# Seven shared chunks, a new order on VectorE, and the last group's tail in two halves, in a masked graph-attention kernel

## The chip, the cores and the metric

One core of a Trainium2 chip. The metric is the device time of one execution in microseconds; 308.13 us is the median of three runs of the kernel before (307.49 to 308.25). Engines are named PE (TensorE), DVE (VectorE), ACT (ScalarE), POOL (GpSimd) and SP (SyncE).

## The reference

```python
def reference(x, adj, neigh, Wx1, bx1, Wx2, bx2, Wn1, bn1, Wn2, bn2, Wv, bv, Wfx, bfx):
    h = jnp.maximum(_layernorm(x, axis=-1), 0.0)
    neib_att = jnp.tanh(neigh @ Wn1 + bn1) @ Wn2 + bn2
    value = neigh @ Wv + bv
    x_att = jnp.tanh(h @ Wx1 + bx1) @ Wx2 + bx2
    ws = jax.nn.leaky_relu(jnp.einsum('nh,mh->nm', x_att, neib_att), negative_slope=0.01)
    ws = jax.nn.softmax(jnp.where(adj > 0, ws, -9e15), axis=1)
    return x + jnp.concatenate([h @ Wfx + bfx, ws @ value], axis=1)
```

x and neigh are 4096x256, the hidden width is 32, the output halves are 128 wide. adj is 4096x4096 int32 (64 MB to read), each entry 1 with probability 0.000977: some four neighbours a row.

## The kernel before

**Tiles and groups.** The 4096 rows are 32 tiles of 128, in G=8 groups of R=4 tiles. Row p of group g holds rows 4p to 4p+3 of the group, so a group's tile r is one row of each partition. A table of 4096 rows of 160 floats (value and tanh part) is made first and written to HBM.

**Finding neighbours.** ACT turns an adj tile into bf16 (`read_adj`, L794); PE folds its 4096 columns with eight products against `bitdiag` and one that adds the column's code (`search`, L590, L592); DVE takes maxima (`cells`, four MAX8, L972), sorts them for half a group at a time (`rank`, L985 to L997) and turns them into up to 16 table indices a row (`decode`, ends at L1028).

**Own and extra neighbours.** The first J=3 of each row are gathered by POOL straight to the row's partition (`own`, 12 indirect DMAs a group, L460). Those beyond three are packed: each tile has CH=2 chunks of 128 places, E=8 a group. `place_extra` (PE, L603) sums the counts of the partitions before; `extra_places` (DVE, L1035 to L1045) makes 0/1 matrices `pick` from the start and end of each partition; `pick_extra` (PE, L613) carries query and places to the chunk, `keep_picked` (ACT) copies them, `extra_rows` (ACT, L854, L856) makes the transposed matrices `pickT` with a Square for each chunk and one Relu over all; `extra_index` (DVE, L1053 to L1062) makes the chunk rows' table indices, and POOL gathers one chunk with each of eight indirect DMAs (`others`, L469).

**Softmax and sum.** `own_scores` (DVE, L1067 to L1086) makes the products of queries and gathered rows; `spread_scores` (PE, L623) carries the extra scores back to their rows; `softmax_in` (DVE, L1091 to L1100), `exponentials` (ACT, L860), `softmax_out` (L1105 to L1109); `own_sum` adds twelve weighted rows (L1121); `give_back` (PE, L631) carries weights to the chunks, `weigh_extra` (DVE, L1127 to L1132) weighs them, `mix` (PE, L641) sums them, `result` (L1139) adds, and SP stores the group (L385).

**Order.** It is written out by hand, each engine for itself, in one loop over i from -1 to 7. Iteration i does the softmax side of group i, the places of group i+1 and the search side of group f=i+2. A product of fp32 shows as two instructions. On DVE the order is: `extra_places(i+1)`, `cells`, `own_scores(i)`, `extra_index(i+1)`, `softmax_in(i)`, `cells`, `softmax_out(i)`, `own_sum(i)`, `shifts(i+3)`, `rank(f, 0)`, `decode(f, 0)`, `left_half(f)` (L959), `cells`, `weigh_extra(i)`, `moments`, `cells`, `result(i)`, `rank(f, 1)`, `keep_q(f)`, `decode(f, 1)`. On PE: `place_extra(i+1)`, `search`, `pick_extra(i+1)`, `spread_scores(i)`, `search`, `wide_x(f)`, `give_back(i)`, `search`, `mix(i)`, `turn_tx(f)` (L570), `make_q(f)` (L574, L575), `search`, `turn_x(f+1)` (L537). On ACT: `copy_T(f)`, `read_adj`, `keep_picked(i+1)`, `extra_rows(i+1)`, `exponentials(i)`, `read_adj`, `normalise(f+1)` (L822, waits for `shifts`), `read_adj`, `tanh_hid(f)` (L829), `copy_txT(f)`, `read_adj`. Near the end `keep_warm` (L659) puts products in PE's waits whose result nobody reads. A check at the end counts tiles whose extra rows don't fit their places (`ends`); with any, all engines run a dense path instead of this one.

## Time and profile before

| | |
|---|---|
| median of the runs | 308.13 us (307.49 to 308.25) |
| the profiled execution's own time | 308.61 us |
| its span | 306.9 us |
| granted TensorE clock, mean | 0.844 of full speed |
| PE / PEld busy | 247.9 us (81%) / 167.6 us (55%) |
| DVE busy | 215.4 us (70%) |
| POOL busy | 193.5 us (63%) |
| ACT busy | 181.1 us (59%) |
| DMA | 93.86 MB, mean 306 GB/s |
| chain that ended last | DVE 35%, PE 29%, DMA 11%, ACT 9%, POOL 7% |

Busy shares are means over stages with different limits. PE is TensorE's matmul, PEld its weight load, which overlaps it. A timeline is the list of instructions of one engine in order of time; a run of equal ones is one row with its count. The bracket at the end of a row is the time that the engine stood idle before it and what ended that; without one it didn't wait. The granted clock of a stretch is given as a share of TensorE's 2.4 GHz.

### The profile page before, as it was taken

The numbers are of one execution on the slowest core, as the hardware profiler recorded it, in microseconds if no ns is written. First come the engines' busy times: TensorE is split into PE (matmuls) and PEld (weight loads), VectorE is DVE, ScalarE is ACT, GpSimd is POOL, SyncE is SP. The second block draws the span as 40 slices with busy tenths as digits, with TensorE's granted clock in tenths as the row PEclk, the third lists the DMA queues.
The fourth block names the chain that finished last, engine by engine and source line by source line (L and its number), as shares of the span: only waits on it lengthen the run. The fifth ranks groups of instructions, "written<-read, shape, count | busy, mean of one in ns | idle before, by whom it ended". The sixth has DMA issues, their size and how long they took to land.

```text
span 306.9 us, 4386 instructions
## 1 busy us (share of the span) xinstructions
PE 247.9 (81%) x1274; PEld 167.6 (55%) x1274; DVE 215.4 (70%) x991; ACT 181.1 (59%) x217; POOL 193.5 (63%) x204
## 2 busy tenths in 40 slices
PE   3997667699488969896999988978997897697493
PEld 3994343274136645564655756654674665365272
DVE  3354551874828797869857998889797979866253
ACT  1117657839968775877559859869885970050000
POOL 6365153377756768675675688777778777778300
PEclk9999789758959695969576999699789959979869
DMA  7999999999999998988888899799989931412202
GB/s 281 414 381 405 354 428 395 436 399 407 399 412 414 397 382 338 336 359 316 313 325 307 292 339 383 288 372 363 413 318 324 379 134 41 125 49 48 89 1 77
DMA packets 17437, 93.86 MB, mean 306 GB/s; under 512 B 4480, under 2 KB 6942, under 8 KB 13312
## 3 DMA queue, kind: packets, MB, share of 16 engines
q1 hardware_dynamic: 7632, 77.84, 64.3%
q0 software_dynamic: 7712, 10.69, 11.0%
q10 hardware_dynamic: 2064, 4.99, 4.3%
q8 instruction: 12, 0.20, 0.3%
q14 instruction: 17, 0.14, 0.1%
HBM read 89.12 MB, written 6.82 MB: 313 GB/s over the span
## 4 chain that ended last, share of the span: by engine, by line
DVE 35%; PE 29%; DMA 11%; ACT 9%; POOL 7%; issue 5%; SPq 1%; POOLq 0%; DVEq 0%; ACTq 0%
DMA adjt<-adj 8%; PE psS L592 8%; ACT bitsall L794 7%; PE psO L623 7%; DVE xall L1121 6%; DVE cand L972 5%; PE psO L641 5%; POOL colsall L460 4%; POOL colsall L469 3%; DVE pick L1045 3%; PE psT L537 3%; DVE colsall L1132 2%; DMA table<-bitsall 2%; DVE passed L1041 2%; PE psT L574 1%
## 5 line engine op out<-in xcount | busy, mean ns | idle before, releaser
L460 POOL DMA_INDIRECT colsall<-table,index x96 | 103.4, 1077 | 54.0 <-DVE index L1028 27.3
L794 ACT ACTIVATE bitsall<-adjt 128x4096 bf16<-128x4096 int32 x32 | 115.4, 3607 | 6.3 <-DMA adjt<-adj 6.3
L469 POOL DMA_INDIRECT colsall<-table,xindex x64 | 65.6, 1024 | 24.2 <-issue 17.9
L592 PE MATMUL psS<-bitsall,bitdiag 128*128 128x512 bf16 x256 | 79.3, 466 | 0.0
L592 PEld LDWEIGHTS psS<-bitsall,bitdiag 128*128 128x128 bf16 x256 | 26.2, 113 | 42.9 <-issue 28.4
L972 DVE MAX8 cand<-psS 128x8 f32<-128x128 f32 x128 | 28.2, 281 | 21.7 <-PE psS L592 21.7
L1121 DVE SCALAR_TENSOR_TENSOR xall<-colsall,pnorm,xall 128x128 f32<-128x128 f32 x96 | 26.1, 345 | 0.3
L564 PEld LDWEIGHTS psW<-wide_all,rowsT 128*128 128x128 f32 x128 | 21.1, 215 | 1.9 <-issue 1.3
L564 PE MATMUL psW<-wide_all,rowsT 128*128 128x160 f32 x128 | 22.1, 323 | 0.0
L590 PE MATMUL psS<-colcode,ones 1*128 1x512 f16 x32 | 14.7, 459 | 8.9 <-ACT bitsall L794 8.9
L613 PE MATMUL psE<-pk,pick 128*128 128x47 f32 x128 | 17.4, 305 | 5.5 <-DVE pick L1045 5.5
L613 PEld LDWEIGHTS psE<-pk,pick 128*128 128x128 f32 x128 | 16.7, 209 | 9.3 <-DVE pick L1045 8.9
L822 ACT ACTIVATE hgrp<-xall,shift,rstd 128x256 f32<-128x256 f32 x32 | 16.6, 587 | 4.5 <-DVE shift L952 4.5
L623 PE MATMUL psO<-spread,taball 128*128 128x13 f32 x64 | 12.6, 340 | 6.7 <-DVE spread L1083 6.7
L836 ACT ACTIVATE txT<-psT 128x128 f32<-128x128 f32 x8 | 2.2, 278 | 26.2 <-PE psT L570 26.2
L804 ACT ACTIVATE rowsT<-psT 128x1024 f32<-128x1024 f32 x8 | 8.2, 1025 | 14.8 <-PE psT L537 14.8
L860 ACT ACTIVATE prob<-leak 128x64 f32<-128x64 f32 x8 | 2.0, 254 | 24.9 <-DVE leak L1100 24.9
L623 PEld LDWEIGHTS psO<-spread,taball 128*128 128x128 f32 x64 | 12.2, 292 | 7.5 <-DVE spread L1083 7.5
L631 PEld LDWEIGHTS psO<-pnorm,pick 128*128 128x128 f32 x128 | 15.3, 193 | 1.5 <-DVE pnorm L1109 1.1
L547 PE MATMUL psW<-wide_all,colsall 128*128 128x160 f32 x64 | 11.6, 345 | 5.2 <-DMA colsall<-neighT 5.2
L641 PE MATMUL psO<-colsall,pickT 128*128 128x128 f32 x64 | 8.9, 297 | 7.8 <-DVE colsall L1132 7.8
L659 PE MATMUL psS<-bitsall,bitdiag 128*128 128x512 bf16 x53 | 15.2, 439 | 0.0
(152 smaller groups left out, 426.4 us busy)
## 6 DMA issues: line engine op xcount, KB each, us to landing
adjt<-adj SPq DMA_DIRECT2D x32, 2048.0 KB, 9.6
xall<-x SPq DMA_DIRECT2D x8, 512.0 KB, 13.3
out<-xall SPq DMA_DIRECT2D x8, 512.0 KB, 10.9
colsall<-neighT ACTq DMA_DIRECT2D x4, 512.0 KB, 7.8
colsall<-neighT SPq DMA_DIRECT2D x4, 512.0 KB, 9.2
colsall<-table,index POOLq DMA_INDIRECT x96
colsall<-table,xindex POOLq DMA_INDIRECT x64
table<-bitsall ACTq DMA_DIRECT2D x3, 320.0 KB, 11.8
```

The source lines that it names most:

```text
L460: nc.gpsimd.indirect_dma_start(cols[b][:, r, j, :], None, table[:, :], bass.IndirectOffsetOnAxis(ap=index[g % 2][:, r, j:j + 1], axis=0), ...
L469: nc.gpsimd.indirect_dma_start(cols[b][:, e // CH, J + e % CH, :], None, table[:, :], bass.IndirectOffsetOnAxis(ap=xindex[:, e:e + 1], axi ...
L564: last = nc.tensor.matmul(psW[:, o:o + TW], rowsT[g % 2][:, k, r * P:(r + 1) * P], wide_w["x"][:, k, :], start=False, stop=r % 2 == 1 and ...
L592: last = nc.tensor.matmul(psS[b][:], bitdiag[:, k, :], bits[c][:, k * CELL:(k + 1) * CELL], start=False, stop=k == NK - 1)
L613: last = nc.tensor.matmul(psPick[:, e, :], pick[g % 2][:, r, c * P:(c + 1) * P], pk[:, R * g + r, 0:PKW], start=True, stop=True)
L623: last = nc.tensor.matmul(psSpread[:, e // CH, :], pickT[g % 2][:, e, :], spread[:, e, :], start=e % CH == 0, stop=e % CH == CH - 1)
L631: last = nc.tensor.matmul(psBack[:, e, :], pick[g % 2][:, r, c * P:(c + 1) * P], pnorm[:, r, J:RANKS], start=True, stop=True)
L641: last = nc.tensor.matmul(psMix[:, r, :], pickT[g % 2][:, e, :], cols[b][:, r, J + c, 0:DO], start=c == 0, stop=c == CH - 1)
L794: nc.scalar.activation(bits[t % NB], adjt[t % NA][:], ACT.Relu, accum_out=adjsum[:, t:t + 1]).then_inc(adj_read, 1)
L822: nc.scalar.activation(hgrp[:, r, :], xall[:, t, :], ACT.Relu, scale=rstd[:, t:t + 1], bias=shift[:, t:t + 1]).then_inc(h_ready, 1)
L972: nc.vector.max(cand[:, r, 8 * s:8 * s + 8], psS[t % 2][:, s * w:(s + 1) * w]).then_inc(cells_kept, 1)
L1121: nc.vector.scalar_tensor_tensor(xr, cols[b][:, r, j, 0:DO], pnorm[:, r, j:j + 1], xr, ALU.mult, ALU.add).then_inc(own_added, 1)
```

## The change

**Chunks.** A group's four tiles share E=7 chunks; tile r has W=224 places from place 224r on, so its rows lie in chunks 0-1, 1-3, 3-5 and 5-6. That gives ten pairs of tile and chunk (`PAIRS`). POOL gathers seven chunks instead of eight; pick, spread, give-back and mix on PE have ten products for eight; ACT has ten Squares and a Relu over 1280 columns for 1024. DVE's `passed` and `pick` are 224 wide instead of 256, its chunk operations have seven chunks instead of eight; the starts are copied to `start`, and `PKS` gets the start plus 224r in an instruction of its own. POOL clears three gaps in `pick` at the beginning.

**Order on DVE.** The second `cells` goes ahead of `softmax_in`, `rank(f, 0)` ahead of `softmax_out`, `decode(f, 0)` ahead of `own_sum` (and so of `shifts`), `rank(f, 1)` ahead of `result`.

**The last group.** Its softmax, weighing, mix and store go in two halves of two tiles. The last three gathered chunks have a semaphore of their own; the first half starts with four chunks. Chunk 3 is shared by both halves, and each weighs it into a buffer of its own. Own products, own scores and the check's sums move into iteration 6, ahead of `result(6)`, and so do the first half's extra scores. Most of the `keep_warm` products of the end go. SP stores two halves of 256 KB.

```diff
...
-    CH = 2
-    E = R * CH
+    E = 7
+    W = E * P // R
+    CHUNKS = [(W * r // P, (W * (r + 1) - 1) // P + 1) for r in range(R)]
+    OF = [[r for r in range(R) if CHUNKS[r][0] <= c < CHUNKS[r][1]] for c in range(E)]
+    PAIRS = [(r, c) for c in range(E) for r in OF[c]]
+    NP = len(PAIRS)
+
+    HALF = [range(0, R // 2), range(R // 2, R)]
+    HC = CHUNKS[R // 2 - 1][1]
+    HFROM = [0, E - HC]
...
+    WIN = [0]
+    for r in range(1, R):
+        WIN.append(WIN[-1] + W + max(P * CHUNKS[r - 1][1] - W * r, W * r - P * CHUNKS[r][0]))
+    LP = WIN[-1] + W
+    GAPS = [(WIN[r] + W, WIN[r + 1]) for r in range(R - 1)]
+    PICK = [[WIN[r] - W * r + P * c for c in range(E)] for r in range(R)]
...
-        colsall = sb("colsall", [P, NCB, R, J + CH, TW])
+        colsall = sb("colsall", [P, NCB, R * J + E, TW])
+        cols = [colsall[:, b, 0:R * J].rearrange("p (r j) w -> p r j w", j=J) for b in range(NCB)]
+        chunk = [colsall[:, b, R * J:] for b in range(NCB)]
...
-            for g in range(G):
+            for g in range(G - 1):
                 store(g)
+            for h in range(2):
+                sp.wait_ge(result_ready, G + h)
+                r0, r1 = HALF[h][0], HALF[h][-1] + 1
+                sp.dma_start(out_v[G - 1, :, r0:r1, :], xall[:, R * (G - 1) + r0:R * (G - 1) + r1, :]).then_inc(out_stored, 16)
...
                     for e in range(E):
-                        if g == G - 1 and e == E - 2:
-                            pool.sem_inc(last_rows, 1)
-                        nc.gpsimd.indirect_dma_start(cols[b][:, e // CH, J + e % CH, :], None, table[:, :],
+                        nc.gpsimd.indirect_dma_start(chunk[b][:, e, :], None, table[:, :],
                                                      bass.IndirectOffsetOnAxis(ap=xindex[:, e:e + 1], axis=0),
-                                                     bounds_check=bound, oob_is_err=False).then_inc(xgathered[b], 16)
+                                                     bounds_check=bound, oob_is_err=False
+                                                     ).then_inc(xgathered_late if g == G - 1 and e >= HC else xgathered[b], 16)
...
+            count_up(tileplace[:], R, 0, 0, W)
+            for p0, p1 in GAPS:
+                nc.gpsimd.memset(pickall[:, :, p0:p1], 0.0).then_inc(consts_ready, 1)
...
-                for e in range(E):
-                    r, c = e // CH, e % CH
-                    last = nc.tensor.matmul(psPick[:, e, :], pick[g % 2][:, r, c * P:(c + 1) * P], pk[:, R * g + r, 0:PKW],
-                                            start=True, stop=True)
+                for r, c in PAIRS:
+                    o = PICK[r][c]
+                    last = nc.tensor.matmul(psPick[:, c, :], pick[g % 2][:, o:o + P], pk[:, R * g + r, 0:PKW],
+                                            start=r == OF[c][0], stop=r == OF[c][-1])
...
+            def spread_half(h):
+                g = G - 1
+                pe.wait_ge(spread_ready, G + h)
+                pe.wait_ge(pickT_ready, G)
+                pe.wait_ge(got_ready, G)
+                for r in HALF[h]:
+                    c0, c1 = CHUNKS[r]
+                    for c in range(c0, c1):
+                        last = nc.tensor.matmul(psSpreadL[h][:, r - HALF[h][0], :], pickT[g % 2][:, PAIRS.index((r, c)), :], spread[:, c, :],
+                                                start=c == c0, stop=c == c1 - 1)
+                last.then_inc(spread_made, 1)
...
+            def mix_half(h):
+                g = G - 1
+                pe.wait_ge(xweighted, G + h)
+                pe.wait_ge(result_ready, G - 1)
+                for r in HALF[h]:
+                    c0, c1 = CHUNKS[r]
+                    for c in range(c0, c1):
+                        last = nc.tensor.matmul(psMixL[h][:, r - HALF[h][0], :], pickT[g % 2][:, PAIRS.index((r, c)), :],
+                                                chunk[(g + 1 + h) % NCB][:, c - HFROM[h], 0:DO],
+                                                start=c == c0, stop=c == c1 - 1)
                 last.then_inc(mixed, 1)
...
                 if i == G - 1:
-                    pe.wait_ge(last_rows, 1)
-                    keep_warm(12)
+                    spread_half(0)
+                    check()
+                    keep_warm(2)
+                    spread_half(1)
+                    keep_warm(3)
+                    give_back_half(0)
+                    keep_warm(3)
+                    mix_half(0)
+                    give_back_half(1)
+                    keep_warm(2)
+                    mix_half(1)
+                    break
...
-                if i >= G - 2:
+                if i == G - 2:
                     keep_warm(7)
...
-                    keep_warm(6)
+                if i == G - 2:
+                    keep_warm(4)
...
+                for n, (r, c) in enumerate(PAIRS):
+                    nc.scalar.activation(pickT[b][:, n, :], rowno[:, P * (r % 2):P * (r % 2 + 1)], ACT.Square,
+                                         bias=got[b][:, c, PKR:PKR + 1]).then_inc(away_from, 1)
+                act.wait_ge(away_from, NP * (g + 1))
...
-                if exists(i):
+                if exists(i) and i < G - 1:
                     exponentials(i)
+                if i == G - 1:
+                    for h in range(2):
+                        rs = slice(HALF[h][0], HALF[h][-1] + 1)
+                        act.wait_ge(shifted, G + h)
+                        nc.scalar.activation(prob[:, rs], masked_s[:, rs], ACT.Exp).then_inc(exp_ready, 1)
...
                 if g > 0:
                     dve.wait_ge(pick_ready, R * g)
+                nc.vector.tensor_copy(start[:], psStart).then_inc(start_copied, 1)
+                nc.vector.tensor_tensor(ends[:, tiles(g)], psStart, extra[:], ALU.add).then_inc(ends_ready, 1)
+                nc.vector.tensor_tensor(pk[:, tiles(g), PKS], psStart, tileplace[:], ALU.add).then_inc(start_copied, 1)
+                dve.wait_ge(ends_ready, g + 1)
                 for r in range(R):
                     nc.vector.tensor_scalar(passed[:, r, :], colno[:], ends[:, R * g + r:R * g + r + 1], None,
                                             ALU.is_ge).then_inc(passed_ready, 1)
+                dve.wait_ge(start_copied, 2 * (g + 1))
                 for r in range(R):
                     dve.wait_ge(passed_ready, R * g + r + 1)
-                    nc.vector.scalar_tensor_tensor(pick[b][:, r, :], colno[:], pk[:, R * g + r, PKS:PKS + 1], passed[:, r, :],
+                    nc.vector.scalar_tensor_tensor(pick[b][:, WIN[r]:WIN[r] + W], colno[:], start[:, r:r + 1], passed[:, r, :],
                                                    ALU.is_ge, ALU.subtract).then_inc(pick_ready, 1)
...
+            def own_half():
+                g = G - 1
+                own_products(g)
+                dve.wait_ge(prod_ready, g + 1)
+                nc.vector.tensor_reduce(rawscore[:], prod, AX.X, ALU.add).then_inc(raw_ready, 1)
...
+            def scores_half(h):
+                g = G - 1
+                b = g % NCB
+                cs = slice(0, HC) if h == 0 else slice(HC, E)
+                if h == 0:
+                    dve.wait_ge(xgathered[b], 16 * (E * (g // NCB) + HC))
+                else:
+                    dve.wait_ge(xgathered_late, 16 * (E - HC))
+                nc.vector.tensor_tensor(prodx[:, cs], chunk[b][:, cs, DO:TW], got[g % 2][:, cs, PKQ:PKW], ALU.mult).then_inc(prodx_ready, 1)
+                dve.wait_ge(prodx_ready, G + h)
+                nc.vector.tensor_reduce(xscore[:, cs], prodx[:, cs], AX.X, ALU.add).then_inc(xscore_ready, 1)
+                dve.wait_ge(xscore_ready, G + h)
+                nc.vector.tensor_tensor(spread[:, cs], slot[g % 2][:, cs], xscore[:, cs].unsqueeze(2).to_broadcast([P, cs.stop - cs.start, X]),
+                                        ALU.mult).then_inc(spread_ready, 1)
...
+            def weigh_half(h):
+                g = G - 1
+                b = g % NCB
+                cs = slice(HFROM[h], HFROM[h] + HC)
+                dve.wait_ge(back_made, G + h)
+                if h == 1:
+                    dve.wait_ge(xweighted, G)
+                nc.vector.tensor_tensor(backx[:, cs], psBackL[h], slot[g % 2][:, cs], ALU.mult).then_inc(backx_ready, 1)
+                dve.wait_ge(backx_ready, G + h)
+                nc.vector.tensor_reduce(xprob[:, cs], backx[:, cs], AX.X, ALU.add).then_inc(xprob_ready, 1)
+                dve.wait_ge(xprob_ready, G + h)
+
+                nc.vector.tensor_tensor(chunk[(g + 1 + h) % NCB][:, 0:HC, 0:DO], chunk[b][:, cs, 0:DO],
+                                        xprob[:, cs].unsqueeze(2).to_broadcast([P, HC, DO]), ALU.mult).then_inc(xweighted, 1)
+
+            def result_half(h):
+                g = G - 1
+                r0, n = HALF[h][0], len(HALF[h])
+                dve.wait_ge(mixed, G + h)
+                dve.wait_ge(own_added, sums_by(h, J - 1) + n)
+                xr = xall[:, R * g + r0:R * g + r0 + n, DO:D]
+                nc.vector.tensor_tensor(xr, psMixL[h], xr, ALU.add).then_inc(result_ready, 1)
...
-            for i in range(-1, G):
+            for i in range(-1, G - 1):
                 f = i + 2
                 if exists(i + 1):
                     extra_places(i + 1)
@@ -1211,44 +1389,59 @@
                     own_scores(i)
                 if exists(i + 1):
                     extra_index(i + 1)
+                if exists(f):
+                    cells(R * f + 1)
                 if exists(i):
                     softmax_in(i)
                 if exists(f):
-                    cells(R * f + 1)
+                    rank(f, 0)
                 if exists(i):
                     softmax_out(i)
+                if exists(f):
+                    decode(f, 0)
                 if exists(i):
-                    own_sum(i, range(J if i < G - 1 else J - 1))
+                    own_sum(i, range(J))
                 if exists(i + 3):
                     shifts(i + 3)
                 if exists(f):
-                    if len(PARTS[f]) > 1:
-                        rank(f, 0)
-                        decode(f, 0)
                     left_half(f)
                     cells(R * f + 2)
                 if exists(i):
                     weigh_extra(i)
-                if i == G - 1:
-                    own_sum(i, [J - 1])
-                    dve.wait_ge(check_sum, 1)
-                    nc.vector.tensor_scalar(flag[:], psCheck[0:1, :], 0.0, None, ALU.is_gt).then_inc(flag_ready, 1)
                 if exists(i + 5):
                     moments(i + 5)
                 if exists(f):
                     cells(R * f + 3)
+                if exists(f):
+                    rank(f, len(PARTS[f]) - 1)
+                if i == G - 2:
+                    dve.wait_ge(adj_read, NT)
+                    nc.vector.tensor_tensor(bad[:, 0, :], adjsum[:], count[:], ALU.not_equal).then_inc(check_step, 1)
+                    nc.vector.tensor_scalar(bad[:, 1, :], ends[:], float(W), None, ALU.is_gt).then_inc(check_step, 1)
+                    dve.wait_ge(check_step, 4)
+                    nc.vector.tensor_reduce(badsum[:], bad[:], AX.XY, ALU.add).then_inc(check_step, 2)
+                    own_half()
+                    scores_half(0)
                 if exists(i):
                     result(i)
                 if exists(f):
-                    rank(f, len(PARTS[f]) - 1)
                     keep_q(f)
                     decode(f, len(PARTS[f]) - 1)
-                if i == G - 2:
-                    dve.wait_ge(adj_read, NT)
-                    nc.vector.tensor_tensor(bad[:, 0, :], adjsum[:], count[:], ALU.not_equal).then_inc(check_step, 1)
-                    nc.vector.tensor_scalar(bad[:, 1, :], ends[:], float(CH * P), None, ALU.is_gt).then_inc(check_step, 1)
-                    dve.wait_ge(check_step, 4)
-                    nc.vector.tensor_reduce(badsum[:], bad[:], AX.XY, ALU.add).then_inc(check_step, 2)
+            softmax_in_half(0)
+            scores_half(1)
+            softmax_out_half(0)
+            own_sum_half(0, range(J - 1))
+            softmax_in_half(1)
+            weigh_half(0)
+            own_sum_half(0, [J - 1])
+            softmax_out_half(1)
+            own_sum_half(1, range(J - 1))
+            result_half(0)
+            weigh_half(1)
+            own_sum_half(1, [J - 1])
+            dve.wait_ge(check_sum, 1)
+            nc.vector.tensor_scalar(flag[:], psCheck[0:1, :], 0.0, None, ALU.is_gt).then_inc(flag_ready, 1)
+            result_half(1)
...
```

## Rows read from the trace of the kernel before

**Rows 1.** Timeline, DVE: start us, us, engine, line, operation, tiles, shapes, [idle before <-releaser].

```profile
92.79 0.17 DVE L1035 COPY pk<-psE 128x4 f32<-128x4 f32 x1 [3.46 <-PE psE L603]
123.93 0.17 DVE L1035 COPY pk<-psE 128x4 f32<-128x4 f32 x1 [2.49 <-PE psE L603]
156.66 0.17 DVE L1035 COPY pk<-psE 128x4 f32<-128x4 f32 x1 [3.76 <-PE psE L603]
211.39 0.17 DVE L1035 COPY pk<-psE 128x4 f32<-128x4 f32 x1 [0.21 <-PE psE L603]
266.00 0.17 DVE L1035 COPY pk<-psE 128x4 f32<-128x4 f32 x1
```

**Rows 2.** Timeline of iteration 4: DVE first, then ACT.

```profile
212.46 1.66 DVE L1045 SCALAR_TENSOR_TENSOR pick<-colno,pk,passed 128x256 f32<-128x256 f16 x4
219.48 0.21 DVE L1091 TENSOR_TENSOR score<-psO,pk 128x52 f32<-128x52 f32 x1 [1.51 <-PE psO L623]
220.64 0.88 DVE L972 MAX8 cand<-psS 128x8 f32<-128x128 f32 x4
229.09 0.69 DVE L959 TENSOR_TENSOR xall<-psW,xall 128x512 f32<-128x512 f32 x1
231.07 1.22 DVE L1132 TENSOR_TENSOR colsall<-colsall,xprob 128x1024 f32<-128x1024 f32 x1
...
216.71 2.44 ACT L854 ACTIVATE taball<-rowno,got 128x128 f32<-128x128 f16 x8
225.52 2.07 ACT L822 ACTIVATE hgrp<-xall,shift,rstd 128x256 f32<-128x256 f32 x4 [0.91 <-DVE shift L952]
231.10 0.26 ACT L829 ACTIVATE tx<-psW 128x128 f32<-128x128 f32 x1
```

**Rows 3.** Timeline of iteration 4, PE: spread, give-back and mix.

```profile
216.86 2.58 PE L623 MATMUL psO<-spread,pickT 128*128 128x13 f32 x16 [0.70 <-DVE spread L1083]
226.49 1.85 PE L631 MATMUL psO<-pnorm,pick 128*128 128x13 f32 x16
232.34 2.05 PE L641 MATMUL psO<-colsall,pickT 128*128 128x128 f32 x16 [1.85 <-DVE colsall L1132]
```

**Rows 4.** Busy time by stretch: length, PE, PEld, DVE, ACT, POOL, PEclk, DMA share, GB/s.

```profile
114.80:121.50 6.70, 6.33 (x26) 3.92 (x25) 6.10 (x37) 3.87 (x3) 5.43 (x6) 0.56 0.89 355
129.60:136.00 6.40, 6.40 (x24) 4.28 (x25) 3.50 (x18) 4.85 (x11) 4.05 (x5) 0.50 0.94 369
177.50:183.00 5.50, 5.12 (x31) 3.37 (x31) 5.33 (x29) 3.29 (x2) 4.28 (x5) 1.00 0.98 382
```

**Rows 5.** Timeline, PE: pick of group 0, spread and mix of group 1, last warm-up.

```profile
62.74 3.49 PE L613 MATMUL psE<-pk,pick 128*128 128x47 f32 x16
129.40 3.59 PE L623 MATMUL psO<-spread,taball 128*128 128x13 f32 x16 [0.70 <-DVE spread L1083]
145.56 3.14 PE L641 MATMUL psO<-colsall,taball 128*128 128x128 f32 x16 [2.66 <-DVE colsall L1132]
293.85 2.96 PE L659 MATMUL psS<-bitsall,bitdiag 128*128 128x512 bf16 x7
```

**Rows 6.** Timeline, POOL: the last group's first and seventh own gather, its last other.

```profile
259.44 1.03 POOL L460 DMA_INDIRECT colsall<-table,index  x1 [0.30 <-issue]
267.35 1.05 POOL L460 DMA_INDIRECT colsall<-table,index  x1 [0.30 <-issue]
285.81 1.00 POOL L469 DMA_INDIRECT colsall<-table,xindex  x1 [0.30 <-issue]
```

**Rows 7.** Timeline, DVE: the last index, the wait for the last row, the last result.

```profile
265.68 0.19 DVE L1028 TENSOR_TENSOR index<-place,away 128x32 uint32<-128x32 f32 x1
288.42 0.42 DVE L1075 TENSOR_TENSOR prodx<-colsall,got 128x256 f32<-128x256 f32 x1 [3.88 <-DMA colsall<-table,xindex]
302.50 0.69 DVE L1139 TENSOR_TENSOR xall<-psO,xall 128x512 f32<-128x512 f32 x1 [1.04 <-PE psO L641]
```

**Rows 8.** Timeline, SP's queue: the last store.

```profile
303.22 0.33 SPq L385 DMA_DIRECT2D out<-xall  x1
```

161 lines of the change are left out of this document (108 added, 53 removed).

## The prediction, made before the changed kernel was run

> **What bounds the kernel now.** I read the chain of waits first, then each engine in order of time around one iteration, then the end. The first two thirds belong to a loop. [rows 1] are the starts of `extra_places`, one per iteration i, called S(i) here: 92.79 us for i=0, 123.93, 156.66, then (i=4) 211.39 and (i=6) 266.00. Two periods take 31.1 and 32.7 us; the next four take (266.00-156.66)/4 = 27.3. Inside a period the chain goes, once round: `passed` and `pick` on DVE, four MAX8, the scores; then `spread_scores` on PE; softmax, cells, softmax out, twelve own sums, rank, decode, `left_half`, cells, `weigh_extra` on DVE; then `mix`, the transpose of tx, `make_q`, a search and `turn_x` on PE. ACT lies beside it with 0.9 us of waiting before `normalise` and the tanh ready about 3 us before PE needs it [rows 2, 3].
>
> Why are two periods longer? The granted clock says so: [rows 4] it is 0.56 of full speed (mostly 1.2 GHz) after the mix of group 0, 0.50 during the spread of group 1, and 1.00 (2.4 GHz) after the mix of group 2. A spread falls to the low level in every period, but a mix only in groups 0 and 1: there PE had stood idle for 2.66 us before it [rows 5], in group 4 for 1.85 us [rows 3].
>
> POOL's gathers form the second bound. [rows 6] shows the last group's: own gathers from 259.44, the seventh at 267.35, the last one from 285.81 to 286.81, at 1.31 us from start to start when nothing stretches them. DVE had the last index at 265.68+0.19 [rows 7], so it is POOL that is late, by 1.5 us there, and DVE then waits 3.88 us for the last row [rows 7]. From there 303.19-288.42 = 14.8 us of serial softmax, PE and DVE follow, and 3.7 us from the last store's issue at 303.22 to the end of the span, 306.9 [rows 8].
>
> **The change part by part.** All times are made against the profiled execution: span 306.9, its own time 308.61, so 1.7 us lie around the span; the median of the runs, 308.13, is 0.5 lower. I apply the sum of differences to the median.
>
> *Seven chunks instead of eight, in ten (tile, chunk) pairs.* POOL loses one gather a group (1.31 us, ten and more in eight groups); as shown below the loop, and not POOL, then sets the end. PE gains two products (four instructions) in each of pick, spread, give-back and mix, 16 to 20 instructions. In a mostly high-clock period: spread 2.58 -> about 3.3 (the new ones fall into its low-clock part, so 0.22 each), give-back 1.85 -> 2.3, mix 2.05 -> 2.56 [rows 3]. Pick gains 0.5; PE waited 0.70 for the scores behind it, so that is hidden, and costs 0.5 if the scores come earlier. ACT gains two Squares (2.44/8 = 0.305 each) and a Relu of 1280 for 1024 columns (+0.2): +0.8 [rows 2]. DVE narrows: `passed`, `pick`, the x-products and the weighing go from 8 units to 7; an eighth of pick's 1.66 and the weighing's 1.22 [rows 2] is 0.36, of which their fixed shares stay and the smaller ones' savings are added: -0.35. The added tensor_tensor for `PKS`, of the size of the copy in [rows 1] (0.17), lies in the latency of `ends`; bounds 0 and +0.2, I take 0. The extra memsets and iotas on POOL run before its first table sum, where the waits list has POOL waiting for DVE; zero, and at most 1 us if that cover were gone.
>
> *DVE's new order.* Four MAX8 (0.8 us) move in front of `softmax_in`, into DVE's wait for the spread, 1.51 us [rows 2]: -0.8 on the loop. Their search is long done. Rank and decode move ahead of the own sums, still inside the loop, so they cost nothing on DVE; rank covers the exponentials. They last from the shift that let ACT go on at 225.52 to `left_half` at 229.09 [rows 2], 3.5 us. But `shifts` stays behind the own sums and so comes 3.5-0.8+0.5 = 3.2 us later. Queued behind that wait on ACT are `normalise` (2.0), a whole `read_adj` (3.8) and the tanh (0.25) that PE's `turn_tx` waits for. In group 4 the tanh ran at 231.10 [rows 2] and mix ended at 234.2 [rows 3]: the slack is 3 us, and it is used up. The tanh ends at 234.6 and PE starts tx at 234.7 instead of 234.23. So a high-clock period becomes 0.45 longer (bounds 0 and +1.0), in i=2, 3 and 4. In i=5 there is no `normalise`; there the terms are +0.5 (spread) -0.8 -0.13 +0.5 (mix): 0. `rank` of the second half goes ahead of `result`, into the wait for the mix: the last index comes 1.3 us earlier against S(6), bounds 0 and 2.0.
>
> *What the idle time does to the clock.* In groups 0 and 1 the spread is +0.9 (low clock), give-back +0.46: PE arrives at the mix 1.3 us later. DVE arrives 0.3 us earlier (+0.6 -0.8 -0.13). The idle time before these mixes falls from 2.66 to about 1.1, under the 1.85 us after which the clock stayed high [rows 3, 5]. I take it that it stays high. Then mix is 2.56 in place of 3.14, or of 3.9 with ten pairs at the low clock; `make_q` saves 0.6; the search behind it, eight products of 512 columns at 0.42 [rows 5] and a ninth, saves half of 3.6; `turn_x` saves up to 0.9. Weighed with DVE's -0.3 and the tanh, which now ends as early as the mix does, i=0 changes by -2.2 (its period had a part of this already) and i=1 by -3.6. If it stays low: +0.5 and +0.65.
>
> The Trainium skill ("TensorE: Matmul & The Clock Gate", HAM oscillation) blames idle gaps of PE and holds a busy PE safe. The trace agrees only in part: the spread of group 1 began with the clock falling after a wait of just 0.70 us, behind products of 47 and 13 columns. By the skill's rule alone the longer spread would be harmless.
>
> *Lead-in, i=-1.* The pick of group 0 runs at the low clock, 3.49 for 16 [rows 5], so +0.87; turn_x, copy and then ACT's unbroken row of work follow it, and ACT adds its 0.8. +1.7 (bounds 0.8 and 1.8).
>
> So S(6) = 266.00 +1.7 -2.2 -3.6 +3x0.45 +0 = 263.25. The last index is then at 263.25-0.13-1.3 = 261.8, and POOL's remaining 13 gathers take what 14 took, 286.81-267.35 = 19.46, less 1.31: 18.15. The last is issued by 280.0, landed by 281.6. That is S(6)+18.3.
>
> *The last group in halves.* Group 6's weighing ended at S(6)+14.6; now +15.4, as its exponentials stand behind ACT's longer `pickT`. Then DVE does the check's three (0.5), own products, sum and score (1.1) and the first half's scores (0.7), while PE does mix(6) (2.56): the first half's spread starts at S(6)+18.0. These scores bring a new wait, for the fourth late row, and behind it `result(6)`, its store and both half mixes are queued; the row lands 3.9 us before the last, at S(6)+14.4, and DVE asks at +17.0, so it costs nothing while 2.6 us of cover last. The late rows are needed at about S(6)+20.5, so the gathers leave the critical path. From there, at high clock: spread 1.2, softmax in 1.2 (219.48 to 220.64, [rows 2]), late scores 0.75, spread 1.3, softmax in 1.25, give-back beyond it 0.65, weigh 1.15, own sums 0.55, softmax out 0.65, own sums 1.1, result 0.4, weigh 1.15, mix 1.3, result 0.4, latencies 0.3: 13.4. At low clock (a warm-up product is 2.96/7 = 0.42 [rows 5], spread 0.22 an instruction) PE adds 4.3: 17.7. The warm-ups left are few (2, 3, 3, 2) between products of 13 columns, so I take 16.2, nearer to the low end. DVE ends at S(6)+34.2; before it was 303.19-266.00 = 37.2. Gain 3.0 (bounds 1.5 and 5.8). The halving adds some 0.16 us of fixed cost for each of 20 more DVE instructions; it is in these figures.
>
> *The last store* has half the bytes. The row of before has 3.7 us from issue to end for 512 KB [rows 8]; bounds 0 and -1.8, I take -0.4, near zero since most of a small transfer is not bytes. The Trainium skill ("DMA: Bandwidth & Descriptors", Anatomy of one DMA) gives about 2 us fixed plus bytes over 436 GB/s, which would be an estimate of -0.6 here; no run here shows it yet.
>
> Sum: -2.75 -3.0 -0.4 = -6.15. 308.13-6.15 = 302.0.
>
> **The rivals.**
> A, the forecast: high clock in both early mixes; 302.0, on its own from 299.5 (high clock in the tail) to 304. For it: groups 2 to 5. Against: the busy 13-column products before those mixes also get longer. 0.45.
> B, one of the two mixes stays low: +2.7 to +4.2, about 305. 0.20.
> C, both stay low: S(6) = 270.2, +4.2-3.0-0.4 = +0.8, 308.9 with this tail, 306.5 with a faster one; say 308.3. The loop's added PE and ACT work then eats what halves and gathers give. 0.16.
> D, slower: the added narrow products pull the clock down in a mix that now has it high (groups 2 to 5). It decides as soon as one does on top of C; each costs about what separates the periods of 32.7 and 27.3, less a share of the spread, 3.6 us: 312. For it: the fall in every spread. Against: idle before these mixes shrinks to some 0.5 us. 0.09.
> E, POOL still sets the end: from group 4's gathers without a pause, four groups save 4x1.31 and the last issue is at 281.6, the late rows land at 283.2, DVE follows with 14 us or so: 297.5 + 3.3 + 1.7 = 302.5 to 304. It needs the loop faster than in A. 0.07.
> F, the change does not do what it says: a tile with more than 224 places would send everything down the dense path. The inputs drawn have 212 at most; 0.01. A plain "nothing moves", 308: 0.02.
>
> **How the numbers follow.** About 0.3%, 0.9 us, is what a measurement can tell from no change. Faster (under 307.2): A, B, E and a quarter of C, 0.76. Same: most of the rest of C, 0.12. Slower: D, a part of C, F: 0.12. The range takes A's low end with the tail all high, 299.0, and C's upper end, 309.0; beyond lie D and the deepest tail.
>
> **What would show it.** Right: PE's idle before the mixes of groups 0 and 1 near 1.1 us and granted clock 1.00 behind them; S(2)-S(1) near 29; ACT's wait before `normalise` near 4 us and PE's tx waiting for the tanh; no wait of DVE for a gather in the last group; POOL waiting for the index in each group. Wrong: periods of 32 and 33 with clock near 0.55 (C); a period over 30 later on (D); a DVE wait for `xindex` rows (E); a last stage from spread to result over 17.7 us. The steps I trust least are the clock, worth 7 us, and the tail, worth 4.

## The result and the profile after

The changed kernel takes 298.58 us (median of four runs, 295.34 to 302.31), the kernel before 307.82 (307.49 to 308.25) beside it: 0.965 of the time, interval 0.958 to 0.972. The profiled execution took 297.03 us, its span is 295.1 (before 306.9), the mean granted clock 0.869 (before 0.844). The forecast was 302.0 with a range from 299.0 to 309.0; the sign and the case (A) came, the time is 3.4 us lower and 0.4 below the range. Here and below a ratio leaves out runs that lie over 1.5% above their kernel's fastest, so it need not be the quotient of the medians.

The loop first, in the timeline of DVE of the changed kernel: the starts S(i) for i=0, 1, 2, 4 and 6, which answer to [rows 1].

```profile
92.61 0.16 DVE L1121 COPY start<-psE 128x4 f32<-128x4 f32 x1 [3.60 <-PE psE L635]
121.04 0.16 DVE L1121 COPY start<-psE 128x4 f32<-128x4 f32 x1 [0.72 <-PE psE L635]
147.68 0.16 DVE L1121 COPY start<-psE 128x4 f32<-128x4 f32 x1 [0.30 <-PE psE L635]
...
202.94 0.16 DVE L1121 COPY start<-psE 128x4 f32<-128x4 f32 x1 [1.51 <-PE psE L635]
...
256.43 0.16 DVE L1121 COPY start<-psE 128x4 f32<-128x4 f32 x1
```

The periods are 28.4, 26.6, 28.6, 26.6, 26.7 and 26.8 us; before they were 31.1, 32.7, then 27.3 in the mean. S(6) comes at 256.43 for 266.00. The next rows are PE's: the spreads of groups 0, 1, 2, 4 and 5, then the mixes of groups 0 and 1 (to [rows 3, 5]).

```profile
97.83 3.86 PE L657 MATMUL psO<-spread,pickT 128*128 128x13 f32 x20 [0.18 <-DVE spread L1165]
126.26 2.40 PE L657 MATMUL psO<-spread,taball 128*128 128x13 f32 x20 [0.18 <-DVE spread L1165]
152.90 4.28 PE L657 MATMUL psO<-spread,pickT 128*128 128x13 f32 x20 [0.18 <-DVE spread L1165]
...
208.16 2.40 PE L657 MATMUL psO<-spread,pickT 128*128 128x13 f32 x20 [0.18 <-DVE spread L1165]
234.85 4.31 PE L657 MATMUL psO<-spread,taball 128*128 128x13 f32 x20 [0.18 <-DVE spread L1165]
```

```profile
113.43 2.50 PE L676 MATMUL psO<-colsall,pickT 128*128 128x128 f32 x20 [1.10 <-DVE colsall L1214]
140.07 2.50 PE L676 MATMUL psO<-colsall,taball 128*128 128x128 f32 x20 [0.84 <-DVE colsall L1214]
```

All six mixes of the loop take 2.4 to 2.5 us; group 0's idle time before it is 1.10 where 1.1 was forecast. Three spreads (groups 1, 3 and 4) take 2.40 for twenty instructions, less than before for sixteen; the other three 3.9 to 4.3. The clock of these stretches, to [rows 4] (columns: stretch, busy us of PE, PEld, DVE, ACT, POOL with counts, granted clock, DMA share, GB/s):

```profile
107.00:112.00 5.00, 5.00 (x37) 3.88 (x35) 4.92 (x20) 1.55 (x4) 3.78 (x5) 1.00 1.01 374
126.30:128.50 2.20, 2.20 (x20) 2.20 (x20) 1.78 (x8) 2.17 (x8) 1.86 (x2) 1.00 1.02 405
129.20:132.00 2.80, 2.80 (x8) 0.95 (x7) 2.57 (x16) 2.77 (x5) 2.19 (x3) 0.50 1.00 413
152.90:157.00 4.10, 4.10 (x20) 4.10 (x20) 1.80 (x9) 4.04 (x12) 3.11 (x4) 0.53 1.01 407
```

The spread of group 1 ran wholly at 2.4 GHz and the search behind it at 1.2 GHz, without the period growing; group 2's spread ran at the low level itself. The waits view (engine, line, releaser: us in all, times, longest), and PE's timeline behind the mix of group 1, show what the late `shifts` does:

```profile
POOL colsall L489 <- DVE index L1112: 23.2, 6, 9.0
...
ACT hgrp L900 <- DVE shift L1036: 14.0, 5, 3.6
```

```profile
142.98 0.33 PE L602 MATMUL psT<-ident,tx 128*128 128x128 f32 x1 [0.41 <-ACT tx L907]
```

The end, to [rows 6 to 8], in the timelines of POOL and DVE: the last gather, its first use (without a wait) and the last `result_half`.

```profile
272.95 1.47 POOL L496 DMA_INDIRECT colsall<-table,xindex  x1 [0.30 <-issue]
```

```profile
279.28 0.25 DVE L1234 TENSOR_TENSOR prodx<-colsall,got 128x96 f32<-128x96 f32 x1
...
290.38 0.42 DVE L1311 TENSOR_TENSOR xall<-psE,xall 128x256 f32<-128x256 f32 x1 [0.89 <-PE psE L710]
```

In PE's timeline of that stage stand mix(6), the mix of group 6, and the spread of the first half:

```profile
273.60 3.62 PE L676 MATMUL psO<-colsall,pickT 128*128 128x128 f32 x20
...
277.06 1.18 PE L688 MATMUL psW<-spread,taball 128*128 128x13 f32 x10
```

The two stores, in SP's queue:

```profile
287.15 4.01 SPq L430 DMA_DIRECT2D out<-xall  x2
```

DVE ends at 290.80, 34.4 us after S(6), 37.2 before. The span's 11.8 us less are 9.6 in S(6), 2.8 behind it, and 0.6 back at the stores.

### The profile page after: what moved, and what is told of

Same layout as the page of the kernel before. It is cut to its first block, busy times and chain, and to the rows that moved or that the text cites. A ratio compares the mean times of both kernels' runs of the same rounds, so it can differ in the third digit from the quotient of the medians.

```text
span 295.1 us, 4657 instructions
## 1 busy us (share of the span) xinstructions
PE 250.0 (85%) x1385; PEld 177.0 (60%) x1385; DVE 218.4 (74%) x1014; ACT 187.2 (63%) x234; POOL 189.5 (64%) x200
## 3 DMA queue, kind: packets, MB, share of 16 engines
q0 software_dynamic: 7328, 10.69, 11.4%
## 4 chain that ended last, share of the span: by engine, by line
PE 37%; DVE 26%; ACT 18%; DMA 11%; issue 5%; SPq 1%; ACTq 0%; DVEq 0%
ACT bitsall L872 13%; PE psS L624 9%; DMA adjt<-adj 9%; PE psO L657 8%; DVE xall L1203 5%; DVE pickall L1131 3%; PE psS L729 3%; ACT hgrp L900 3%; PE psT L569 2%; PE psO L665 2%; PE psO L676 2%; DVE cand L1056 2%; PE psE L645 2%; DVE passed L1126 2%; DMA table<-bitsall 2%
## 5 line engine op out<-in xcount | busy, mean ns | idle before, releaser
L624 PE MATMUL psS<-bitsall,bitdiag 128*128 128x512 bf16 x256 | 76.5, 453 | 0.0
L496 POOL DMA_INDIRECT colsall<-table,xindex x56 | 61.1, 1091 | 18.6 <-issue 15.7
L645 PEld LDWEIGHTS psE<-pk,pickall 128*128 128x128 f32 x160 | 19.4, 198 | 8.1 <-DVE pickall L1131 7.8
L645 PE MATMUL psE<-pk,pickall 128*128 128x47 f32 x160 | 20.0, 294 | 4.3 <-DVE pickall L1131 4.3
L665 PEld LDWEIGHTS psO<-pnorm,pickall 128*128 128x128 f32 x140 | 18.5, 212 | 0.4 <-DVE pnorm L1191 0.4
L665 PE MATMUL psO<-pnorm,pickall 128*128 128x13 f32 x140 | 18.1, 271 | 0.0
L579 PE MATMUL psW<-wide_all,colsall 128*128 128x160 f32 x64 | 11.6, 345 | 5.1 <-DMA colsall<-neighT 5.1
L657 PE MATMUL psO<-spread,pickT 128*128 128x13 f32 x80 | 14.0, 320 | 0.5 <-DVE spread L1165 0.5
L657 PEld LDWEIGHTS psO<-spread,pickT 128*128 128x128 f32 x80 | 13.7, 267 | 0.9 <-DVE spread L1165 0.9
L579 PEld LDWEIGHTS psW<-wide_all,colsall 128*128 128x128 f32 x64 | 10.9, 226 | 5.1 <-DMA wide_all<-wide 5.1
L676 PEld LDWEIGHTS psO<-colsall,pickT 128*128 128x128 f32 x80 | 10.4, 211 | 4.0 <-DVE colsall L1214 3.9
## 6 DMA issues: line engine op xcount, KB each, us to landing
table<-bitsall ACTq DMA_DIRECT2D x3, 320.0 KB, 11.8
```

The lines of the kernel that those rows point to most:

```text
L496: nc.gpsimd.indirect_dma_start(chunk[b][:, e, :], None, table[:, :], bass.IndirectOffsetOnAxis(ap=xindex[:, e:e + 1], axis=0), bounds_chec ...
L624: last = nc.tensor.matmul(psS[b][:], bitdiag[:, k, :], bits[c][:, k * CELL:(k + 1) * CELL], start=False, stop=k == NK - 1)
L645: last = nc.tensor.matmul(psPick[:, c, :], pick[g % 2][:, o:o + P], pk[:, R * g + r, 0:PKW], start=r == OF[c][0], stop=r == OF[c][-1])
L657: last = nc.tensor.matmul(psSpread[:, r, :], pickT[g % 2][:, PAIRS.index((r, c)), :], spread[:, c, :], start=c == c0, stop=c == c1 - 1)
L665: last = nc.tensor.matmul(psBack[:, c, :], pick[g % 2][:, o:o + P], pnorm[:, r, J:RANKS], start=r == OF[c][0], stop=r == OF[c][-1])
L676: last = nc.tensor.matmul(psMix[:, r, :], pickT[g % 2][:, PAIRS.index((r, c)), :], chunk[b][:, c, 0:DO], start=c == c0, stop=c == c1 - 1)
```

## The experiments

Each was run beside the kernel before. Times are medians, with lowest and highest. The runs of the kernel before differ from batch to batch, so the ratios of two rows are not compared finely. S(6), the six spreads (i=0 to 5) and T, the time from S(6) to DVE's end, are of the profiled execution.

| kernel | median (range), runs | ratio, interval | S(6) | spreads | T |
|---|---|---|---|---|---|
| `x_rep` | 300.16 (296.4 to 304.4), 6 | 0.971, 0.964 to 0.978 | 255.4 | 4.2 2.4 2.4 4.3 2.4 3.7 | 38.3 |
| `x_rep2` | 298.61 (295.1 to 301.4), 6 | 0.974, 0.961 to 0.987 | 254.4 | 4.4 2.8 2.7 2.6 2.4 2.4 | 38.3 |
| `b_warm` | 301.72 (297.9 to 304.6), 6 | 0.986, 0.976 to 0.995 | 256.5 | 3.4 3.6 2.2 2.0 2.0 3.6 | 38.2 |
| `x_oldorder` | 307.01 (302.5 to 310.7), 6 | 0.989, 0.981 to 0.997 | 261.1 | 4.4 3.3 4.2 2.7 3.1 3.5 | 38.4 |
| `b_order` | 303.82 (300.1 to 307.4), 12 | 0.990, 0.985 to 0.996 | 257.0 | 2.8 3.1 3.4 3.6 3.1 3.4 | 40.8 |
| `x_cells` | 304.32 (301.3 to 307.3), 6 | 0.993, 0.985 to 1.002 | 259.2 | 3.8 4.5 2.7 3.3 3.9 4.4 | 37.7 |
| `x_eight` | 300.76 (298.9 to 302.2), 6 | 0.976, 0.971 to 0.980 | 258.2 | 3.0 3.5 2.7 2.6 2.3 3.5 | 38.1 |
| `x_gather` | 302.03 (297.6 to 302.7), 6 | 0.987, 0.975 to 0.999 | 259.7 | 4.0 3.6 4.0 3.5 4.0 2.4 | 38.3 |
| `x_fill` | 301.24 (296.7 to 307.6), 6 | 0.983, 0.972 to 0.993 | 253.1 | 4.3 2.8 2.9 2.8 2.9 2.9 | 40.4 |
| `x_pad` | 306.73 (303.4 to 316.2), 12 | none given | 261.5 | 4.4 3.6 2.4 2.4 3.5 4.4 | 36.2 |
| `x_shift` | 295.41 (293.9 to 299.7), 6 | 0.973, 0.965 to 0.981 | 251.8 | 4.2 2.4 4.0 4.2 2.4 3.8 | 35.9 |
| `x_whole` | 301.83 (297.0 to 305.5), 6 | 0.971, 0.964 to 0.978 | 256.3 | 3.8 4.4 3.0 3.0 3.1 3.3 | 41.0 |
| `x_store` | 298.08 (296.9 to 303.8), 6 | 0.978, 0.970 to 0.986 | 252.2 | 4.3 2.5 2.4 4.5 2.7 2.4 | 39.4 |
| `v_tail` | 291.09 (289.7 to 294.8), 6 | 0.953, 0.946 to 0.959 | 253.9 | 4.2 2.4 4.0 4.3 2.4 4.0 | 31.5 |
| `v_best` | 295.19 (291.7 to 297.9), 6 | 0.958, 0.947 to 0.969 | 252.9 | 3.9 4.3 2.4 4.2 2.4 3.7 | 39.2 |

**The changed kernel again, twice** (`x_rep`, `x_rep2`): no edit.

> The changed kernel as it is, once more, beside the kernels that undo one part of it. Theory 1 (the clock in the spreads differs from execution to execution): the times lie between 295 and 302 us again, and a profile of it has S(6) other than 256.4 us, with each period either near 26.6 us (spread of 20 instructions in 2.4 us, high clock) or near 28.6 us (spread in about 4.3 us, low clock); S(6) grows by 1.9 for each low spread more. Rival (the clock falls at fixed places of the program): the same two spreads, of iterations 2 and 5, run at the low clock, and times agree within 1 us.

> The changed kernel once more, beside the padded one. Theory 1: its profile has another set of low spreads than the two profiles there are (iterations 0, 2, 5 and 0, 3, 5), and the sum of differences holds: each spread at 4.3 instead of 2.4 makes its period 2.0 us longer. Rival: the same set as one of them and periods that don't follow the spreads.

The gain stands. But the loop's low-clock stretches met other spreads: groups 0, 3 and 5 in `x_rep`, group 0 alone in `x_rep2`; 0, 2 and 5 in the first profile. In iterations 0 to 4 a high-clock spread mostly goes with a period of 26.6, one of 4.3 with 28.6: 2.0 us each (iteration 5, which has no `normalise`: 24.9 and 26.8). But a spread isn't the only place on the chain where the low level costs. In iteration 4 of `x_rep` the spread took 2.44 and the period was 28.6: there the search behind tx ran in 3.23 us for eight products, which take 1.90 at the high level, and that stage was 1.7 us longer.

```profile
224.68 3.23 PE L624 MATMUL psS<-bitsall,bitdiag 128*128 128x512 bf16 x8
```

S(0) alone moved by 2.8 us (92.61, 89.85, 92.41). In both, mix(6) was cold, that is at the low level, and so were the mixes of the halves. PE's timeline of `x_rep`, and its clock by stretch:

```profile
271.07 4.64 PE L676 MATMUL psO<-colsall,pickT 128*128 128x128 f32 x20 [1.57 <-DVE colsall L1214]
...
285.07 2.50 PE L710 MATMUL psO<-colsall,taball 128*128 128x128 f32 x10
```

```profile
271.20:275.70 4.50, 4.50 (x22) 4.50 (x22) 2.12 (x8) 0.00 (x0) 1.70 (x2) 0.50 0.14 32
276.00:293.00 17.00, 15.39 (x70) 12.16 (x70) 9.89 (x40) 0.46 (x2) 0.00 (x0) 0.60 0.12 46
```

So T is 34.4 or 38.3 for one and the same program; where less than 3 us is at stake below, it rests on rows, not on medians.

**Is it idle time that lowered the early mixes' clock?** Nothing of the change, but PE kept busy before each mix.

```diff
+                if exists(i) and exists(f):
+                    pe.wait_ge(got_ready, i + 2)
+                    for k in range(6):
+                        nc.tensor.matmul(psE[:], identb[:], bitdiag[:, 0:4, :].rearrange("p k w -> p (k w)"), start=True, stop=True)
                 if exists(i):
                     mix(i)
```

> The kernel before with one thing added: six products of 512 columns whose result nobody reads (1.3 us at the high clock) on PE between the last search of an iteration and the mix, in the 1.6 to 2.7 us for which PE waits there. Theory 1 (the idle time before the mix lets the clock fall in iterations 0 and 1): PE's wait falls to about 1.3 us there, both mixes run at 2.05 us, the two periods of 31.1 and 32.7 become 28.5 and 28.9, and the time falls by 5 to 7 us to about 302. Rival (the 13-column products of spread and give-back make it fall): the mixes of iterations 0 and 1 still take 2.8 and 3.1 us, and the time stays within 1 us of 307.8.

PE's timeline of `b_warm` has the mixes of groups 0 and 1 so, and the clock behind each is 1.00:

```profile
112.58 2.05 PE L641 MATMUL psO<-colsall,pickT 128*128 128x128 f32 x16 [1.14 <-DVE colsall L1136]
...
141.04 2.05 PE L641 MATMUL psO<-colsall,taball 128*128 128x128 f32 x16
```

```profile
112.60:118.50 5.90, 5.53 (x34) 3.78 (x35) 5.73 (x34) 3.72 (x3) 4.87 (x6) 1.00 1.01 407
141.00:147.00 6.00, 5.59 (x35) 3.83 (x36) 5.83 (x34) 3.76 (x3) 4.78 (x5) 1.00 0.97 372
```

The first two periods fall from 31.1 and 32.7 to 28.1 and 28.5, by 7.3 us together; S(6) comes 9.5 earlier, of which 1.7 are the lead-in's. In one profile of each kernel that is shown: without the idle time before these mixes the two long periods are gone. What the added products are, wide ones, could be a part of it; but `x_oldorder` and `b_order` below add no products and have high-clock mixes behind shorter idle time too. By medians it gains only 5.3, as POOL then sets the end (DVE waits 3.8 us for the last row).

**The order, undone and alone.** `x_oldorder` puts the second `cells` behind `softmax_in`, `rank` and `decode` of half 0 behind `shifts`, `rank` of half 1 behind `result`; `b_order` is the kernel before with only the new order in the loop; `x_cells` keeps of it only the second `cells` (and `rank(f, 1)`).

> The new order in the loop undone: seven chunks and the halves kept, but cells, softmax, rank, decode and shifts in the order of before. Theory 1 (the order is worth the four MAX8 and, through the idle time of PE before the mix, the clock): periods of 27.1 us or more, PE idle before the mixes of groups 0 and 1 of about 2 us, and some mix at the low clock; ACT's wait before normalise back at 0.9 and no wait of PE for the tanh; median 302 to 305. Rival (the order gives nothing, since shifts and tanh take it back): median within 1 us of the changed kernel.

> The kernel before with the new order in the loop alone: eight chunks, the last group whole. Theory 1 (with eight chunks POOL takes over, so the order pays only in part): POOL goes on without a pause from group 4, DVE waits 1 to 4 us for rows in the last group, median 302 to 304. Rival (the order pays in full, 6.8 us, also without the seven chunks): median 300 or less.

> Of the new order in the loop only one step kept: four MAX8 ahead of softmax_in; rank and decode follow the own sums again and shifts is early again. Theory 1 (that step is the whole gain of the order, and the other moves cost 0.4 us a period through the tanh): a high-clock period of 26.3 to 26.6 with ACT's wait for shift at 0.9 and no wait of PE for the tanh, softmax_out waits 0.3 us for the exponentials; median as with the shift ahead, 1 to 2 us below the changed kernel. Rival (the earlier rank and decode give gathers a lead that matters): DVE waits for rows in the last group, median above that of the changed kernel.

Without the order the change is worth 0.8 us by medians, with it 7.7 in the same batch: the order carries 6.9 (S(6) moves by 4.7 to 6.7). Alone it gives 3.5, and its end is POOL's again: no pause from gather to gather, and 3.3 us of DVE's waiting for the last row. `x_oldorder` refutes a part of my reading: its early mixes have PE idle 0.99 and 1.53 us and ran at 2.50. The wider spread and give-back were enough to keep them warm. So was the order alone: in `b_order`, with sixteen products, they ran in 2.05 behind 1.27 and 1.30 us of idle time, and its two first periods are 27.7 and 27.6. With seven chunks there, the order's worth is not the mixes'. It lies in every period, 28.4 in the mean for 27.3. Three stretches show where, in DVE's timelines (us, means over i=0 to 5: from S(i) to the first use of the spread's scores; from there to the end of the weighing; from there to S(i+1)):

| kernel | to the scores | to the weighing's end | to the next start |
|---|---|---|---|
| before | 8.4 | 12.6 | 7.8 |
| changed kernel | 8.5 | 11.4 | 7.4 |
| `x_rep2` | 8.1 | 11.6 | 7.3 |
| `x_oldorder` | 8.9 | 12.5 | 7.0 |
| `x_cells` | 9.0 | 12.2 | 6.9 |
| `x_shift` | 8.8 | 11.4 | 6.9 |

Of the 1.1 us a period 1.1 lie in the middle stretch, which is DVE's: the MAX8's 0.8 and 0.3 that no term of mine had. The late tanh takes 0.4 back in the last stretch, and the spreads, 3.6 in the mean for 3.3, are worth another 0.3 in the first; against `x_rep2`, whose spreads take 2.9 in the mean, that is 0.7. The chip's clock is thus a part of the order's worth as measured, and why it is kinder to this order was not settled. In `x_cells` a new wait stood in DVE's timeline, seven times (2.7 us in all):

```profile
130.25 0.22 DVE L1187 TENSOR_REDUCE zsum<-prob 128x4 f32<-128x64 f32 x1 [0.32 <-ACT prob L939]
```

With the MAX8 gone from there and no `rank` in their place, nothing lies between `softmax_in` and `softmax_out`, and `zsum` waits 0.3 to 0.8 us for the exponentials. The 0.8 came in iteration 2, behind a high-clock spread: `softmax_in` was done at 157.07, but the exponentials stood in ACT's queue behind the Relu over ten pairs.

```profile
156.43 1.27 ACT L935 ACTIVATE taball<-taball 128x1280 f32<-128x1280 f32 x1
157.61 0.24 ACT L939 ACTIVATE prob<-leak 128x64 f32<-128x64 f32 x1
```

So the MAX8 step pays only together with `rank`'s; taken alone it left 27.3 to 28.8 us a period, where I had expected 26.3 to 26.6.

**Seven chunks: POOL or nothing?** `x_eight` puts E = 8 back (with no gaps to clear, and `vmean` laid into `pickT0` for room), `x_gather` gathers one chunk's rows a second time, unused, in each group (for room it lays `vmean` into `pickT0` as well, and in both ACT's first `extra_rows` waits until that row is stored).

```diff
...
-    E = 7
+    E = 8
...
```

> Chunks undone: eight chunks, 256 places a tile, the new order and the halves kept. Theory 1 (shorter PE and ACT work wins in the loop, POOL becomes the bound): the loop's period would be 26.4 at the high clock, but POOL needs 20 gathers of 1.31 us, 26.2 and about 1 us of stretching, so POOL goes without a pause from group 4 on and DVE waits for rows in the last group; median 300 us, 1 to 2 above the changed kernel. Rival (POOL has room also with eight): no wait for rows, and the median is that of the changed kernel or up to 1 us below it.

```diff
...
+                        if e == 0:
+                            pool.wait_ge(again_done, 16 * g)
+                            nc.gpsimd.indirect_dma_start(again[:, :], None, table[:, :],
+                                                         bass.IndirectOffsetOnAxis(ap=xindex[:, e:e + 1], axis=0),
+                                                         bounds_check=bound, oob_is_err=False).then_inc(again_done, 16)
...
```

> The changed kernel with one gather more for each group, to a buffer that nobody reads: POOL has 20 gathers a group as in the kernel before, all else is that of seven chunks. Theory 1 (POOL has about 1.3 us of room in each group, no more): POOL's waits for the index shrink from 1.2 us or more to near nothing, the last chunk row comes 2 to 5 us later, DVE waits for it in the last group by 0 to 2 us; median 0 to 2 us above the changed kernel. Rival (gathers don't matter at all after the change): no wait for rows, median unchanged.

With eight chunks POOL waits for an index only at the start and is late at the end, in DVE's timeline of `x_eight`:

```profile
278.37 0.29 DVE L1234 TENSOR_TENSOR prodx<-colsall,got 128x128 f32<-128x128 f32 x1 [3.21 <-DMA colsall<-table,xindex]
```

The medians differ by 0.6 only, which the scatter can hide. Seven chunks save this wait (4.5 us in two) and pay with four more instructions in every pick, spread, give-back and mix. `x_gather` doesn't say the same: no DVE wait for a row came, and POOL still waited for indices, 20.6 us in seven. Its periods are long by low-clock stretches: five spreads of 3.5 to 4.0, and 1.7 us each in the searches behind the mixes of groups 0 and 2. So an extra gather alone didn't make POOL the bound; its median, 1.9 to 3.5 us above those of the changed kernel in other batches, can't be laid to the gather by these rows, nor cleared of it.

**The late shift.** `shifts` goes ahead of `softmax_in`, which needs nothing from it.

```diff
                     cells(R * f + 1)
+                if exists(i + 3):
+                    shifts(i + 3)
                 if exists(i):
                     softmax_in(i)
...
-                if exists(i + 3):
-                    shifts(i + 3)
...
```

> The changed kernel with shifts(i+3) moved on DVE from behind the own sums to ahead of softmax_in, into the wait for the spread. Theory 1 (the late shift makes the tanh and so PE's turn_tx late by 0.41 us): ACT's wait of 3 us before normalise is gone, PE no longer waits for the tanh, a high-clock period falls from 26.65 to 26.25 in iterations 0, 1, 3, 4, and S(6) falls by 1.6 to 2; median 298 to 299 beside 300.2. Rival (the search behind waits for adj or another engine then): periods stay at 26.65.

The chain of work that ended last shows the cause best (start us, us, what). In the changed kernel, iteration 4, it leaves DVE for ACT behind the own sums:

```profile
218.03 0.87 DVE xall L1203 x3
219.04 0.10 issue
219.15 0.37 issue
219.51 0.12 ACT hgrp L900
219.63 0.37 issue
220.01 1.08 ACT hgrp L900 x2
221.08 3.60 ACT bitsall L872 x2
224.68 0.17 ACT tx L907
224.90 0.34 PE psT L602
```

In `x_shift`, the same iteration, it goes through weighing and mix:

```profile
217.69 1.10 DVE colsall L1214
218.79 0.04 issue
218.83 2.50 PE psO L676 x20
221.33 0.12 PE psT L602
```

PE's wait for tx is gone and the good periods are 26.0 to 26.3 for 26.6. From the weighing's end to the next start it takes 7.0 to 7.2 us where the changed kernel takes 7.66 in each of the iterations 0 to 4, so the late tanh costs 0.5 to 0.6 there, a little more than the 0.45 of the forecast. By medians `x_shift` lies 11.6 us under the kernel before beside it, the changed kernel 7.7 to 9.2 in its three batches; that holds the scatter as well.

**What decides a spread's clock?** `x_fill` puts two wide products before each spread (`psO<-identb,bitdiag`, 512 columns); `x_pad` puts 0.6 us of DVE work before the own sums, so that a period has another length.

```diff
-                pe.wait_ge(spread_ready, g + 1)
...
+                for k in range(2):
+                    nc.tensor.matmul(psO[:], identb[:], bitdiag[:, 0:4, :].rearrange("p k w -> p (k w)"), start=True, stop=True)
+                pe.wait_ge(spread_ready, g + 1)
                 for r in range(R):
```

> The changed kernel with two products of 512 columns (0.43 us) between pick and spread, of which 0.18 us lies in a wait: every spread starts 0.25 us later. Theory 1 (the narrow products of pick and spread let the clock fall, and wide ones hold it): no spread or one at the low clock in the loop, periods near 26.9 throughout, median 297 to 299 and the runs closer together. Rival (where it falls isn't set by so little): as many low spreads as before, two or three, and the median 1.5 us above that of the changed kernel.

```diff
+                    nc.vector.tensor_tensor(prod, prod, prod, ALU.max).then_inc(padded, 1)
+                    nc.vector.tensor_tensor(prodx[:, 0:4], prodx[:, 0:4], prodx[:, 0:4], ALU.max).then_inc(padded, 1)
+                    dve.wait_ge(padded, 2 * (i + 1))
                 if exists(i):
                     own_sum(i, range(J))
```

> The changed kernel with 0.6 us of idle arithmetic on DVE ahead of the own sums in iterations 0 to 5, on the loop. Theory 1 (where the low stretches fall depends on the period's length: near 27.3 us they keep their place in every period, at 26.65 they wander): all later spreads take the same time within 0.3 us, either all near 2.4 to 3 or all near 4.3; the runs lie closer together than those of the changed kernel or in two clusters; the median follows from six periods of 27.3 (S(6) near 258, 1 us above) or of 29. Rival (it is the idle time alone): the added 0.6 us of idle time makes more spreads and mixes low, times spread as widely, and some spreads differ by 2 us.

`x_fill` evened them out: 2.8 to 2.9 in five groups and 27.3 us in four periods, between the 26.6 and the 28.6 of the changed kernel. That is 0.7 more than its good periods, 1.3 less than its bad ones; S(6) is early at 253.1, but that is the lead-in's doing (S(0) at 89.58 for 92.61; from there to S(6) it takes as long as the changed kernel, 163.6 for 163.8), and a cold tail (T 40.4) took it back. `x_pad` refuted its theory: the low stretches came and went (4.4, 3.6, 2.4, 2.4, 3.5, 4.4) as in the kernel without padding, so the length of a period does not fix their place. 3.6 us of padding cost 8.1 by medians against `x_rep2`. In the two profiles the loop, S(0) to S(6), is 9.5 us longer: 3.9 in DVE's stretch with the padding, 3.8 up to the spread's scores (the low spreads), and 1.8 behind the mixes, nearly all in iteration 3, where the search ran low.

**The halves and the store.** `x_whole` undoes the halves (with the `keep_warm` products of before), `x_store` stores the last group at once.

> The halves undone: last group whole as before, with its warm-up products and one store; seven chunks and the new order kept. Theory 1 (halves hide gathers and are worth about 3 us): DVE ends at S(6)+37. Rival (the gathers come early enough by the seven chunks alone, so the whole tail has no wait for rows, and halving gives nothing): DVE ends at S(6)+34.5, and the median is within 1 us of the changed kernel.

```diff
...
-            for h in range(2):
-                sp.wait_ge(result_ready, G + h)
-                r0, r1 = HALF[h][0], HALF[h][-1] + 1
-                sp.dma_start(out_v[G - 1, :, r0:r1, :], xall[:, R * (G - 1) + r0:R * (G - 1) + r1, :]).then_inc(out_stored, 16)
+            sp.wait_ge(result_ready, G + 1)
+            sp.dma_start(out_v[G - 1], xall[:, tiles(G - 1), :]).then_inc(out_stored, 16)
...
```

> The changed kernel with the last group stored in one transfer of 512 KB after the second half. Theory 1 (the store in halves takes nothing off the end, since the 4.3 us from the last result to the end of the span are not bytes): from the end of the last result to the end of the span 3.7 us, as before the change; median within the spread of the changed kernel. Rival (bytes count): 5 us, or 0.7 more than with halves.

The halves are worth 1.7 us by medians in the same batch; in the profiles T is 41.0 whole (I had expected 37) and 34.4 or 38.3 halved, and from S(6) to the end of the span it is 44.5 for 38.7 and 41.0, with one profile of `x_whole`. With one store 3.7 us pass in `x_store` from DVE's end to the span's end (3.5 to 4.0 in the five profiles with one store); with two it was 4.3 (first profile), 2.7 (`x_rep`) and 2.6 (`x_rep2`). Over all twelve profiles with two stores it goes by their distance: 2.4 to 2.7 us in six where the second was issued 5.5 to 5.7 us behind the first, 3.7 to 4.3 in six where it was 3.0 to 3.7 us. A smaller last store thus gives no steady gain: when the second half is fast, its store ends later behind it. The median of `x_store` is 8.8 us under the kernel before beside it, within the 7.7 to 9.2 of the changed kernel.

**A better kernel.** `v_tail` is `x_shift` with seven `keep_warm` products for four before mix(6), six for two before the second half's spread, five for two before its mix. `v_best` also moves the check and the own products of group 7 ahead of `softmax_out(6)`.

```diff
...
                 if i == G - 2:
-                    keep_warm(4)
+                    keep_warm(7)
...
```

> The changed kernel with shifts ahead of softmax_in and more products whose result nobody reads around the tail: 7 for 4 before mix of group 6, 6 for 2 before the second half's spread, 5 for 2 before the second half's mix. Theory 1 (the tail's length is set by the clock that idle time before mix(6) and between the halves brings down): mix(6) runs in 2.5 us at the high clock in the profile, and DVE ends at S(6)+34 or less, where profiles of the changed kernel had 34.4 and 38.3; median 293 to 295, 1 to 2 below that of the shift alone. Rival (the narrow products of the halves bring it down anyway, and the fillers only cost): DVE ends at S(6)+38 or more.

> The kernel with early shifts and a warm tail (291.1 us), with the check's sums and the last group's own products moved into DVE's wait for the exponentials of group 6. Theory 1 (the tail is a serial chain of DVE and PE from there on, so 1.3 us of DVE work taken out of it shortens it): DVE ends at S(6)+30.3 against 31.5, median 290. Rival (the mix of group 6 on PE, which lies beside it, is the longer way): S(6)+31.2, median unchanged.

PE's timeline of `v_tail`, and its last stage's clock:

```profile
269.53 3.19 PE L676 MATMUL psO<-colsall,pickT 128*128 128x128 f32 x20
...
279.84 1.38 PE L710 MATMUL psO<-colsall,taball 128*128 128x128 f32 x10 [0.61 <-DVE colsall L1302]
...
283.52 1.38 PE L710 MATMUL psE<-colsall,taball 128*128 128x128 f32 x10 [0.18 <-DVE colsall L1302]
```

```profile
272.60:285.00 12.40, 11.02 (x79) 8.27 (x79) 9.97 (x41) 0.46 (x2) 0.00 (x0) 1.00 0.17 65
```

291.09 us beats both kernels: its slowest run, 294.8, is under the fastest of the changed kernel, 295.1. T is 31.5, for 35.9 in `x_shift`; which of the three fillings does it was not tried apart. `v_best` gave nothing. The own products that it moved ahead of `softmax_out(6)` waited 0.6 us for a gathered row, so that `zsum` came 3.8 us behind the scores where it comes 2.6 behind them in `v_tail`; its spread of group 6 and its give-back ran low (4.44 us for 2.40), and DVE then waited 4.1 us for mix(6), which was on the longer way. Its T is 39.2 in the one profile there is, with the same unread products as `v_tail`: they don't secure a warm tail.

## Why the prediction was right in kind and short in size

- **The bound.** Right: the loop sets the end, and POOL with seven chunks doesn't (it waits 23.2 us in six for the index; DVE for no row).
- **The early mixes' clock.** Right in mechanism (`b_warm`) and in its number, 1.1 us of idle time (before, it was 2.60 us in group 0 and 2.66 in group 1). i=0 gave 28.4 for a forecast 28.9, i=1 26.6 for 29.1.
- **The step that failed: "A spread falls to the low level in every period".** It was read off the six spreads of before, 2.5 to 3.6 us for sixteen instructions, and I priced the new one of twenty at 3.3 in the high-clock periods and at 4.5 in group 1. Three of six ran wholly at 2.4 GHz in 2.40 (groups 1, 3 and 4). A cost that runs from 2.40 to 4.45 us was put in as a fixed one in between. In time against the forecast: i=1 -2.5, i=3 -1.1, i=4 -1.3; i=2, whose spread was low, came +0.7. The repeats show the same with other groups. The six spreads together took 19.7 us for the 22.0 of my prices: 2.3 of the 4.9 us by which the loop, S(0) to S(6), came out shorter. Why a given spread is met and another not stays open; `x_pad` refuted the period's length.
- **The lead-in.** Forecast +1.7, measured -0.2, a miss of 1.9 us: the pick of group 0 took 3.02 (forecast 4.36), partly at the high level. That is 1.3 of it, and the clock, not the count of instructions; the rest has no row of its own. S(0) of one program moved by 2.8 us over three profiles, of which the pick's clock (2.33 us in both repeats) makes 0.7. Lead-in and loop, 1.9 and 4.9, are the 6.8 us by which S(6) came early (256.43 for 263.25).
- **DVE's order.** Its terms hold as far as they could be seen: the late shift costs 0.5 to 0.6 for a forecast 0.45, the scores' wait shrank, `rank` does cover the exponentials. Their sum, some 0.4 us a period, is a third of what undoing the order cost (1.1). The rest was missing from my sum: DVE's stretch from the scores to the end of the weighing fell by 1.2 us against the kernel before, for 0.93 in my terms, some 1.8 us over the six periods, and the spreads have their share. What makes these 0.3 us on DVE was not taken apart, and 0.8 of the loop's 4.9 us stay without a place. The seven chunks, which I had down as what frees the loop from POOL, are worth 0.6 us by medians; that they cost on PE nearly what they save on POOL is argued, not shown.
- **The tail.** S(6)+34.4 for S(6)+34.2, but this is luck: two misses cancel. The first half's spread started at S(6)+20.6 for a forecast 18.0, since mix(6) started at +17.2 for +15.4 and took 3.62 for a priced 2.56; from there the halves took 13.7 us, near my high-clock 13.4, where I had put 16.2. The same program gave 38.3 twice: the halves started at S(6)+20.1, as mix(6) fell to the low level (4.64), and took 18.2, near my low-clock 17.7. My low-clock end (18.0+17.7=35.7) priced the halves' products but left mix(6) at the high level, which is 2.1 of the 2.6 us beyond it.
- **The store.** Forecast -0.4, measured +0.6, and -1.0 in the repeats: not a matter of bytes. The estimate of -0.6 by the Trainium skill ("DMA: Bandwidth & Descriptors", Anatomy of one DMA) isn't borne out either: against `x_store`, where one whole store ended in 3.7, the second of two halves took 0.6 longer in the first profile and 1.0 less in the repeats. The Trainium skill gives this fit there for transfers that GpSimd issues; SyncE issues this store.

The sum against the profiled execution: forecast 308.61-6.15 = 302.5, measured 297.0. The loop makes -6.8 of the difference, the tail +0.2, the stores +1.0, and 1.9 us lie around the span for 1.7: -5.4. The median is 1.6 above that execution, and the forecast, made for the median, is 0.5 under this sum, which leaves 3.4.

The Trainium skill ("TensorE: Matmul & The Clock Gate", What's actually happening) states that one kernel shows different numbers of low-clock products from run to run, and puts the first ramp to the high level under 1% of a typical span. The traces agree with the first (spreads in `x_rep`, `x_rep2`). The second is about a kernel's start and says nothing of falls in its middle: the sixteen runs of the changed kernel take 295.1 to 304.4 us, 3%, and the low stretches in its profiles lie in the loop and the tail.

## What to carry to other kernels

Where a stage can run at either of two clock levels, price it at both and forecast with both sums, as a fixed value between them hides what the stage can save or cost (some spreads are met in part, 2.6 to 3.3 us in `x_rep2` and `x_whole`); take one program's profile more than once before reading a 3 us difference. Before moving work on one engine, ask what it covered on another: here a sort of 2 us hid exponentials, and `shifts` behind the own sums put a whole adj read onto the chain. When work is cut from a tail, count what kept PE busy in it: with three unread products more before mix(6) and seven more behind it, the tail took 31.5 us, where it had taken 35.9 in `x_shift`, which has the same order, and 34.4 to 38.3 in the changed kernel, but 39.2 in `v_best` with the same products; the halving gained 1.7.

## What the runs showed of the hardware

- PE's clock falls also where PE is almost never idle: the spread of group 2 of the changed kernel ran at 0.53 behind waits of 0.53 us (before the pick) and 0.18, group 1's at 1.00 behind waits of the same kind. With 0.71 to 1.57 us of idle time before them all thirteen such mixes in the loops of the changed kernel (first profile), `x_oldorder` and `b_warm` ran at the high level. At the end of the kernel the same idle time goes with either: mix(6) of `x_rep`, after 1.57 us, ran at 0.50, that of `b_warm`, after 1.57 us, at the high level (2.05 us for sixteen).
- A spread of twenty instructions takes 2.40 us at the high level and 4.3 to 4.45 at the low one, and the period grows by 2.0. A low stretch on the search behind tx costs 1.7 instead: iteration 4 of `x_rep`, 0 and 2 of `x_gather`, 3 of `x_pad`.
- The kernel before, 307.29 us in the median of 23 runs beside the last batch, ran once in 298.09, with the highest mean clock of the 23, 0.873.
- Two stores of 256 KB, the second issued 3.0 to 3.7 us after the first, ended 3.7 to 4.3 us after DVE (six profiles); with 5.5 to 5.7 us between them, 2.4 to 2.7 (six profiles). Why is open.
